# A decoder layer on one core: setup work moved among the first groups, and the order of tasks written anew

**Profile.** The page is one execution under the profiler, slowest core; times in us unless marked ns, Lnnn a source line. Parts: engine busy times, 40 slices in busy tenths (PEclk is TensorE's granted clock), DMA queues, the critical chain, the costliest instruction groups (busy, mean ns, idle before and its releaser), DMA issues.

```text
span 951.2 us, 21378 instructions
## 1 busy us (share of the span) xinstructions
PE 826.1 (87%) x7992; PEld 599.9 (63%) x7992; DVE 780.0 (82%) x2287; ACT 703.2 (74%) x1371; POOL 196.8 (21%) x237
## 2 busy tenths in 40 slices
PE   3279999999999999999999999999999999986432
PEld 2166776776767767776676776767767776744311
DVE  2165466989999999999999999999999999887745
ACT  1267768878788888888888888788888888754432
POOL 6100011212221212212131222222212212222121
PEclk9569999999999999999999999999999999997555
DMA  5112020202010111102020202010111102000000
GB/s 157 36 23 55 14 46 12 47 12 44 25 38 18 44 17 31 38 24 46 23 46 24 46 24 46 24 38 20 42 17 35 35 12 46 13 24 11 1 11 22
DMA packets 51300, 30.65 MB, mean 32 GB/s; under 512 B 40411, under 2 KB 42413, under 8 KB 50941
## 3 DMA queue, kind: packets, MB, share of 16 engines
q1 hardware_dynamic: 48844, 27.11, 12.4%
q10 hardware_dynamic: 2352, 2.18, 0.8%
HBM read 16.68 MB, written 4.19 MB: 22 GB/s over the span
## 4 chain that ended last, share of the span: by engine, by line
PE 51%; ACT 20%; DVE 16%; issue 7%; SPq 3%; POOL 1%; DMA 1%; ACTq 0%; POOLq 0%; DVEq 0%
PE pM L1228 8%; PE pP L1191 5%; ACT x L695 5%; PE pP L1193 4%; PE pP L1192 4%; DVE conv L887 3%; DVE fa L1046 3%; PE pDec L1218 3%; DVE fa L1044 2%; ACT L560 2%; PE pC L1249 2%; ACT fa L636 2%; PE pC L1334 2%; PE pA L1267 2%; PE pDec L1215 2%
## 5 line engine op out<-in xcount | busy, mean ns | idle before, releaser
L554 ACT ACTIVATE P<-pP 128x512 f32<-128x512 f32 x256 | 147.8, 597 | 32.9 <-PE pP L1193 30.1
L1191 PE MATMUL pP<-xn_hi,G_hi 128*128 128x256 f32 x512 | 158.8, 310 | 0.1
L1192 PE MATMUL pP<-xn_lo,G_hi 128*128 128x256 f32 x512 | 143.7, 281 | 0.0
L1193 PE MATMUL pP<-xn_hi,G_lo 128*128 128x256 f32 x512 | 143.6, 280 | 0.0
L1228 PE MATMUL pM<-P,xnT 128*64 128x512 f32 x512 | 133.7, 602 | 0.0
L1191 PEld LDWEIGHTS pP<-xn_hi,G_hi 128*128 128x128 f32 x512 | 97.4, 190 | 20.8 <-issue 13.0
L932 DVE TENSOR_TENSOR ML<-pM,Lm 128x512 f32<-128x512 f32 x128 | 87.6, 685 | 19.1 <-ACT Lm L560 10.1
L1192 PEld LDWEIGHTS pP<-xn_lo,G_hi 128*128 128x128 f32 x512 | 97.8, 191 | 1.4
L1193 PEld LDWEIGHTS pP<-xn_hi,G_lo 128*128 128x128 f32 x512 | 97.3, 190 | 0.0
L471 POOL TENSOR_TENSOR u<-u,fa 128x512 f32<-128x512 f32 x32 | 40.9, 1279 | 242.8 <-ACT u L641 242.8
L480 POOL TENSOR_TENSOR rs_c<-ve_c,half_pow 128x4 f32<-128x4 f32 x48 | 51.2, 1067 | 172.4 <-DVE nm_c L1018 102.4
(11 more groups left out here) (214 smaller groups left out, 2070.5 us busy)
## 6 DMA issues: line engine op xcount, KB each, us to landing
v_nat<-vT SPq DMA_DIRECT2D x256, 32.0 KB, 2.1
x_in<-in_x SPq DMA_DIRECT2D x16, 256.0 KB, 2.9
x_res<-in_x SPq DMA_DIRECT2D x16, 256.0 KB, 2.7
ctxT<-in_ctx_t SPq DMA_DIRECT2D x16, 256.0 KB, 3.0
out_x<-x SPq DMA_DIRECT2D x16, 256.0 KB, 2.0
P<-in_wc ACTq DMA_DIRECT2D x1, 1024.0 KB, 7.5
P<-in_wb SPq DMA_DIRECT2D x1, 1024.0 KB, 8.2
fa<-in_w_t ACTq DMA_DIRECT2D x1, 256.0 KB
```

What stands on the lines that cost most here:

```text
L554: act.activation(flat(P[:, half, 2 * pair:2 * pair + 2, :]), pP[k % 2][:, :], ACT.Copy)\
L1191: pe.matmul(dst, w_hi, x_hi, start=True, stop=False)
L1192: pe.matmul(dst, w_hi, x_lo, start=False, stop=False)
L1193: return pe.matmul(dst, w_lo, x_hi, start=False, stop=True)
```

**Starting point.**

| what | us |
|---|---|
| median of three runs (lowest, highest) | 953.85 (952.76, 954.5) |
| the profiled execution, its own time | 952.97 |
| its span, first to last instruction | 951.2 |
| TensorE busy (share of the span) | 826.1 (87%) |
| VectorE busy | 780.0 (82%) |
| ScalarE busy | 703.2 (74%) |
| GpSimd busy | 196.8 (21%) |
| mean granted clock of TensorE | 0.937 |

**Computes.**

```python
x = _layernorm(x + _L0_attn_ref(x, ...), axis=-1)
x = _layernorm(x + _L0_xattn_ref(x, ctx, ctx, mask, ...), axis=-1)
x = _layernorm(x + _L0_ffn_ref(x, w1, conv_w, conv_b, w2), axis=-1)
```

**Modification.** The loads are ordered anew. x comes first, then the first block's projection weights (`s_first`), then the head weights in two halves with a semaphore for each, then the other early loads, all on SP but for the identity and the C weights; the later loads all follow on SP. The setup becomes tasks: `head_products`, `head_high`, `head_low` (through the banks pDec, pM, pY, pD), `split_projections`, `rates`, `constants`, `memory_mask`, `weight_sums`, `weight_products` and `weights` stand between tasks of the first groups, and each waits only for what it uses (`decay(0, 0)`, `place_v(0)` and `place_cum(0)` for GpSimd's constants, `keys(0)` for the later weights). `rms_rsqrt(0)` comes on GpSimd ahead of most clearing of tiles. ML gets four buffers. `scales_spread` uses transposes in place of products with the identity. In the last batch the four `ffn_up` write four banks. Each engine's list is now three: `fill` (the first groups, written out), `body(g)` for g from 4 to 11, and `drain`; the orders differ from before. `mask_values` waits in addition for the attention scores of the batch before. Sizes are written as tables (SIZES, LATE) that hold 4 everywhere, so that slices such as `0:width(n)` are the same as before.

```diff
+ML_DEEP = 4
...
-        ML = sb("ML", [128, 2, 512])
+        ML = sb("ML", [128, ML_DEEP, 512])
...
+        first_loads = [(nw[:, :], norm_w), (wvg[:, 0:JJ, :], w_val), (wvg[:, JJ:2 * JJ, :], w_gate)]
...
+        def ffn_bank(d, c):
+            return (pD, pA, pP[0], pP[1])[c] if d == LATE_BATCHES - 1 else pD
...
-            sp.dma_start(wb_s, wb).then_inc(s_head, 16)
...
             load_x(0)
+            for dst, src in first_loads:
+                sp.dma_start(dst, src).then_inc(s_first, 16)
+            for i in range(2):
+                heads = slice(HH * i, HH * i + HH)
+                sp.dma_start(wb_s[:, heads, :], wb[:, heads, :]).then_inc(s_head[i], 16)
             sp.wait_ge(s_pool0, POOL_TILES)
-            for dst, src in loads[ON_ACT:]:
+            for dst, src in loads:
                 sp.dma_start(dst, src).then_inc(s_w, 16)
             load_x(1)
-            for dst, src in later_loads[ON_ACT:]:
+            for dst, src in later_loads:
                 sp.dma_start(dst, src).then_inc(s_later, 16)
...
+            pool.wait_ge(s_pool0, POOL_TILES)
+            rms_rsqrt(0)
             pool.memset(own_head[:, :, :], 0.0).then_inc(s_pool0, 1)
...
             pool.wait_ge(s_pool0, 11)
-            rms_rsqrt(0)
             pool.wait_ge(s_w, LOADED)
...
-            act.dma_start(wc_s, wc).then_inc(s_head, 16)
-            for dst, src in loads[:ON_ACT]:
-                act.dma_start(dst, src).then_inc(s_w, 16)
-            for dst, src in later_loads[:ON_ACT]:
-                act.dma_start(dst, src).then_inc(s_later, 16)
...
-            act.wait_ge(s_w, LOADED)
-            act.activation(neg_a[:, :], neg_a[:, :], ACT.Exp).then_inc(s_act0, 1)
-            act.wait_ge(s_pool0, POOL_SETUP)
+            act.dma_start(id_f[:, :], ident).then_inc(s_first, 16)
+            for i in range(2):
+                heads = slice(HH * i, HH * i + HH)
+                act.dma_start(wc_s[:, heads, :], wc[:, heads, :]).then_inc(s_head[i], 16)
...
             rms_apply(0)
-            act.wait_ge(s_dve0, DVE_FIRST)
+            act.wait_ge(s_first, FIRST_LOADED)
...
             def mask_values(c):
                 dve.wait_ge(m_loaded.sem, m_loaded.at(c, 16))
-                dve.tensor_scalar(m_rows[:, :], flat(m_in[:, :, :]), 0.0, MASKED, ALU.is_equal, ALU.mult)\
+                dve.wait_ge(c_mm.sem, c_mm.at(c - 1, C_SC))
...
-            pe.wait_ge(s_head, 32)
...
+            def head_products(b):
+                if b % 2 == 0:
+                    pe.wait_ge(s_head[b // 2], 32)
...
             def ffn_up(d, c):
-                d_turn(d, D_H + c)
...
+                if d < LATE_BATCHES - 1 or c == 0:
+                    d_turn(d, D_H + c)
+                elif c == 1:
+                    a_turn(BATCHES, A_XT)
+                else:
+                    pe.wait_ge(p_copied.sem, p_copied.at(BATCHES, 0))
+                weights, w, to = w1[:, 128 * c:128 * c + 128], late_width(d), ffn_bank(d, c)
...
-                    last = pe.matmul(bank(pD, t), us[:, t:t + 1].broadcast_to([128, 128]), id_f[:, :],
-                                     start=True, stop=True)
+                    last = pe.transpose(bank(pD, t), us[:, t:t + 1].broadcast_to([128, 128]), id_f[:, :])
```

More of the change, by code:

```diff
@@ L66, in at, with unit @@
     def at(self, group, events):
-        value = group * self.per + events
-        return max(value, 0) if isinstance(value, int) else value
+        return max(group * self.per + events, 0)
+    def unit(self, number):
+        if number < 0:
+            return 0
+        group = max(g for g in range(BATCHES) if FIRST_UNIT[g] <= number)
+        return self.at(group, per_unit(group) * (number - FIRST_UNIT[group] + 1))
 class Chain:
@@ L446, in body, with drain @@
                 store(g - 3)
-            iterations(sp, body)
-            sp.wait_ge(stored.sem, stored.at(NG - 1, 16))
+            def drain():
+                load_x(14)
+                load_c(12)
+                move_v(13)
+                store(9)
+                load_x(15)
+                load_c(13)
+                move_v(14)
+                store(10)
+                load_c(14)
+                move_v(15)
+                store(11)
+                load_c(15)
+                store(12)
+                store(13)
+                store(14)
+                store(15)
+            fill()
+            for g in range(4, 12):
+                body(g)
+            drain()
+            sp.wait_ge(stored.sem, stored.at(LATE_BATCHES - 1, 16))
         @block.gpsimd
@@ L799, in _, with stats @@
+            fill()
+            for g in range(4, 12):
+                body(g)
+            drain()
         @block.vector
         def _(dve):
-            def stats(chain, group, src, st, mv):
-                for t in range(T):
+            def stats(chain, group, tiles_in, src, st, mv):
+                for t in range(tiles_in):
                     last = dve.bn_stats(st[:, t, :], src[:, t, :])
@@ L1397, in ffn_down @@
                 d_turn(d, D_Y)
-                for t in range(T):
+                for t in range(LATE[d]):
                     for c in range(FB):
@@ new lines, in body @@
+            def body(g):
+                decay(g - 1, 5)
+                scores(g - 1, 4)
+                head_values(g - 1, 2)
+                head_values(g - 1, 3)
+                ffn_up(g - 3, 3)
+                head_pair(g, 0, 2)
+                head_pair(g, 0, 3)
+                x1_transposed(g - 2)
+                decay(g - 1, 6)
+                scores(g - 1, 5)
+                queries(g - 2)
+                project(g, A_GATE[1], 3)
+                head_pair(g, 0, 4)
+                attention_scores(g - 2)
+                scores(g - 1, 6)
+                head_values(g - 1, 4)
+                head_values(g - 1, 5)
+                head_pair(g, 0, 5)
+                maxima_transposed(g - 3)
+                weights_transposed(g - 2)
+                decay(g - 1, 7)
+                cum_transposed(g)
+                scores(g - 1, 7)
+                attend(g - 2)
+                head_pair(g, 0, 6)
+                scales_spread(g - 3)
+                head_pair(g, 0, 7)
+                v_transposed(g, 0)
+                decay(g, 0)
+                head_pair(g, 1, 0)
+                head_pair(g, 1, 1)
+                v_transposed(g, 1)
+                keys(g - 1)
+                decay(g, 1)
+                scores(g, 0)
+                head_values(g - 1, 6)
+                head_values(g - 1, 7)
+                x_transposed(g + 1)
+                context_values(g - 1)
+                head_pair(g, 1, 2)
+                ffn_down(g - 3)
+                decay(g, 2)
+                scores(g, 1)
+                project_dt(g + 1)
+                head_pair(g, 1, 3)
+                output_projection(g - 1)
+                project(g + 1, A_VAL[0], 0)
+                head_pair(g, 1, 4)
+                head_pair(g, 1, 5)
+                memory_scores(g - 1)
+                quantised_transposed(g - 2)
+                decay(g, 3)
+                scores(g, 2)
+                project(g + 1, A_VAL[1], 1)
+                ffn_up(g - 2, 0)
+                memory_values(g - 1)
+                head_values(g, 0)
+                head_values(g, 1)
+                head_pair(g, 1, 6)
+                ffn_up(g - 2, 1)
+                memory_read(g - 1)
+                head_pair(g, 1, 7)
+                decay(g, 4)
+                scores(g, 3)
+                cum_sums(g + 1)
+                ffn_up(g - 2, 2)
+                head_pair(g + 1, 0, 0)
+                head_pair(g + 1, 0, 1)
+                project(g + 1, A_GATE[0], 2)
```

2481 lines of the change are left out of this document (2030 added, 451 removed).

**Outcome.** Change in run time: -6.0%.

The changed kernel takes 896.02 us (median of 4 runs, 894.32 to 898.77), the kernel before 953.78 in the same session: a ratio of 0.9398, 95% interval 0.937 to 0.9426. Faster by some 58 us, where 909 (895 to 926) was forecast: the direction and most of the mechanisms were right, and the gain was larger than the sum, 1 us inside the range's lower end. The profiled execution took 894.32 us, its span 892.2, against 952.97 and 951.2.

What follows compares the result with a forecast made beforehand. The prediction took the start as a chain of waits and the middle as bound by TensorE. Start 22, periods 19.4 and end 2.9 us sum to 44.3, taken from 953.85: 909 us, range 895 to 926.

Steps and rivals of the forecast that it cites:

- The start: Setup and first groups: removing waits saves 25.7 us, less 1.8 and 2, so 22 us, bounds 15 to 27.
- I keep 25.5: From `project_dt(0)` to the first `decay(0, 0)`: the value convolution chain stays the same, so the stretch still takes 25.5 us.
- Two v transposes and the later weights' products: Start: work formerly done by the first `decay(0, 0)` now comes later, costing 1.8 us.
- `memory_mask` inside the first groups: Start: it holds ScalarE 3.3 us with other tasks queued behind; cost taken as 2 us, between 0 and 4.
- The periods: Thirteen whole periods: 0.45 us from the spread and 1.0 from the order each, about 19 us, bounds -7 to 25.
- TensorE is the bound, so 0.45 us a period is won: Whole periods: `scales_spread` by four transposes (0.44 us) in place of eight matmuls (0.89) shortens each period by 0.45 us.
- 3 us behind: Whole periods: VectorE, busy 47.68 of 50.86 us, was placed 3 us behind the bound TensorE.
- The end: Last FFN: four banks save 1.9 us and the cheaper last spread 1.0, together 2.9 us, bounds 1 to 6.
- New waits for old: Rival, periods: TensorE's three waits are replaced by others as large, so only 0.45 us a period; 922 us, chance 0.22.
- The slow start: Rival, start: TensorE's clock stays at 1.2 GHz longer or small loads land at 20.9; 913 to 916 us, chance 0.11.
- The spread does not get cheaper: Rival, `scales_spread`: the broadcast operand, not the mode, sets its time; 13 x 0.45 lost, 915 us, chance 0.04.
- The slower case: Rival, periods: `x_transposed(g + 1)` waits longer for the placing of v; 968 us at a 4 us wait, chance 0.05.

Runs made afterwards that it cites:

- e4: Changed kernel with `rms_apply(0)` again waiting for GpSimd's constants and `memory_mask` again ahead of `norm_weight(0)` on ScalarE: 923.29 us, ratio 0.9688.
- e12: Changed kernel with an earlier start (small loads and later loads reordered, `project_dt(0)` ahead of the head products) and `x1_shifted` moved from VectorE to GpSimd: 886.76 us.
- e5: Changed kernel with `scales_spread` done by products with the identity again, nothing else: 899.23 us, ratio 0.9448.
- e2: Kernel before with its own setup, spread and order up to iteration 3, then the changed kernel's order, with ML in four buffers: 938.02 us.
- e1: Changed kernel with every engine's tasks in the order of the kernel before, from period 4 to the end: 918.61 us, ratio 0.9636.
- e8: Changed kernel with more small loads first on ScalarE's queue, v_bd cleared earlier, and `project_dt(0)` and the first value product ahead of the head products: 892.66 us.
- e3: Changed kernel with `rms_apply(0)` waiting once more for GpSimd's decay constants: 911.74 us, ratio 0.9566.
- e7: Changed kernel with `x1_shifted`, one addition for each batch, moved from VectorE to GpSimd: 889.44 us, ratio 0.9345.
- e9: Changed kernel with the last FFN's four products through the single bank pD again: 898.18 us, ratio 0.9421.

**Why the prediction was right, and where it was short.**

**The start: 24.9 us to `project_dt(0)` where 25.7 was forecast, 29.5 to `project_dt(3)` where 22.** The timeline of the changed kernel, beside the earlier trace rows:

```profile
6.65 1.27 ACT L788 ACTIVATE xs<-x_in,rstd_a 128x128 f32<-128x128 f32 x4 [3.17 <-POOL rstd_a L591]
...
9.70 4.35 DVE L1537 CAST wvg_hi<-fa 128x512 fp32r<-128x512 f32 x1 [4.25 <-DMA fa<-in_w_gate]
...
18.38 0.43 PE L2433 MATMUL pA<-dtb_row,one_row 1*128 1x64 f32 x2 [2.63 <-DVE xn_lo L1597]
...
31.15 0.66 PE L2443 MATMUL pA<-ld,tri 128*128 128x64 f32 x2 [2.64 <-DVE conv L1604]
...
39.90 0.41 PE L2368 MATMUL pDec<-cum,own_head 128*128 128x64 bf16 x8
```

`project_dt(0)` came at 18.38 (forecast 17.5). The terms behind it were mis-sized. From there to `project_dt(3)` the prediction takes off 3.8 us (nothing up to `decay(0, 0)`, then 1.8 and 2), and the trace won 4.6 (113.71 to 109.12). e4 shows nearly the same without the sooner start: its `project_dt(0)` is 2.8 us later than the kernel before's, its `project_dt(3)` 1.4 sooner, so the new first lists won 4.3. "I keep 25.5" is the first term: to `decay(0, 0)` it took 21.5. All but 0.3 of the difference lies behind the sums (`cum_sums`), first before, then now:

```profile
56.35:68.74 12.39, 12.00 (x69) 10.92 (x70) 8.02 (x31) 7.58 (x14) 1.03 (x1) 0.74 0.26 37
31.15:39.90 8.75, 8.48 (x42) 7.39 (x43) 5.14 (x19) 4.11 (x8) 0.00 (x0) 0.67 0.40 53
```

TensorE is full in both, with 42 matmuls in place of 69: three of the eight head pairs ahead of `decay(0, 0)` now lie in the gaps of the value chain, and the two v transposes behind the decay. The prediction named both moves, but counted the first as nothing and the second as a loss. The clock is not the reason; it was lower there than before (0.67, 0.74). The other two terms, "Two v transposes and the later weights' products" and "`memory_mask` inside the first groups", can't be told apart from the rest: of the 28.8 us at `decay(0, 0)` 25.2 are left at `project_dt(1)`, and 28.5 are there again at `project_dt(2)`. While `memory_mask` held ScalarE TensorE was busy 3.92 of the 4.20 us from 59.9 to 64.1, so little of its 2 us shows.

The clock was low twice here, from 20 to 22 (0.50) and in these stages (columns as in the earlier trace rows):

```profile
28.00:30.00 2.00, 0.51 (x5) 0.30 (x3) 1.23 (x2) 2.00 (x4) 0.31 (x1) 1.00 0.14 20
30.00:32.00 2.00, 0.85 (x4) 0.88 (x5) 1.12 (x3) 1.27 (x3) 0.00 (x0) 0.51 0.39 53
...
36.00:38.00 2.00, 2.00 (x11) 1.79 (x12) 0.81 (x4) 1.00 (x3) 0.00 (x0) 0.79 0.38 52
38.00:40.00 2.00, 1.86 (x20) 1.56 (x18) 1.92 (x11) 1.39 (x3) 0.00 (x0) 1.00 0.51 57
```

After the hole that the value chain leaves (TensorE busy 0.51 of 2 us), it was at 1.2 GHz from 30 to 36 and at 2.4 GHz by 38. A like hole need not do it: in e12 TensorE was busy 0.59 of the 2 us from 24 to 26, and the clock read 1.00 there and up to `decay(0, 0)`. The rule that the prediction weighed (the Trainium skill, "TensorE: Matmul & The Clock Gate", section "HAM oscillation — how this bites in real kernels") fits the row of the changed kernel, but its 913 to 916 did not come: the old kernel spent the same stretch at the low clock until about 62.7 of its 43.25 to 68.74.

**The periods: 48.95 us where 49.4 was forecast, and for a partly wrong reason.** TensorE's idle time fell by 0.9 where 1.0 was forecast (1.53 to 0.63). The step that failed is "TensorE is the bound, so 0.45 us a period is won" by the spread. The transposes are as cheap as forecast, 0.35 us from start to start against 0.89:

```profile
509.07 0.60 PE L2571 MATMUL pD<-id_f,us 128*128 128x128 f32 x4
509.42 0.36 PE L2334 MATMUL pP<-xn_hi,G_hi 128*128 128x256 f32 x1
```

but in the new order they hardly matter (e5). VectorE's floor of about 49 sets the period, and the order alone reaches it (e2). The prediction set VectorE "3 us behind" by its busy time and left out its 1.4 us of own gaps. It also held TensorE's busy time for fixed work: with 495 matmuls a period it was 49.21 us in the old order (e1) and 48.32 in the new; why, no run shows. The sum carries the periods as 19.4, where 13 x 1.45 is 18.9.

**The end: 3.5 us in the last FFN where 2.9 was forecast, and 4.1 ahead of it, where one period's 1.45 was.** From `quantised_transposed(15)` to the end it took 39.3 us, now 35.8. The bias stands straight behind the tanh, and the last spread is half as long, as the earlier trace rows let expect:

```profile
862.57 0.63 ACT L846 ACTIVATE u<-fa 128x512 f32<-128x512 f32 x1 [1.59 <-DVE fa L1780]
863.11 0.76 ACT L841 ACTIVATE fa<-pA,fcb,fcw 128x512 f32<-128x512 f32 x1
...
876.35 1.11 PE L2571 MATMUL pD<-id_f,us 128*128 128x128 f32 x4 [1.20 <-DVE us L1804]
```

The rest lies in `drain` between the last `project_dt` and this chain, for which the prediction had no term; of these 4.1 us up to 2.6 can be chance, by the 175.25 to 177.84 above.

**The range.** The start's 29.5 us lie outside its own bounds (15 to 27). That 896 is still in the range is in part luck: the lower end adds up the best case of every part, and the measured time is 1 us above it.

**The rivals.** New waits for old came in part: 0.46 us a period in place of 1.44. The slow start did not come. "The spread does not get cheaper" was wrong on the spread itself, but in the new order it earned some 3 us, not 6. The slower case is refuted: TensorE's wait for the placing of v is gone from the list.

**What to carry to other kernels.**

Work out the floor of every engine near the bound, not of the busiest alone: its busy time and the gaps that no other engine ends. Here that held for VectorE, whose busy time the reorder moved by 0.3 us a period. TensorE's busy time was no floor: it stood above VectorE's 49.05 in the old profile (49.33) and fell by 0.9 with the order. Once one engine sits at its floor, a cut on another wins little. Follow a wait through the queues, too: behind a removed wait stands what the same late event holds up elsewhere, here a transfer on SP between two groups of loads.

**What the runs showed of the hardware.**

VectorE's first cast took 4.35 us (9.70 to 14.05) in the changed kernel, while GpSimd cleared tiles from 9.28 on:

```profile
9.28 3.56 POOL L621 MEMSET v_bd<- 128x2048 f32 x2
```

In e8, with that clearing moved to 1.05 us, the same cast took 0.42:

```profile
13.45 0.42 DVE L1542 CAST wvg_hi<-fa 128x512 fp32r<-128x512 f32 x1
```

The Trainium skill, page "SBUF — State Buffer", section "SBUF: two separate sides", calls the port that the two share an exclusive lock, held for a whole instruction. That one engine shuts out the other agrees with the two durations. But the cast outlasted several clearings, each of which started before the last had ended: in the seven traces with this order of clearing (the changed kernel, e1, e3, e4, e5, e7, e9) it began between 7.99 and 10.04 and ended 0.27 to 0.28 us after the last of them (13.78 in the changed kernel). It cost nothing in the changed kernel's chain, where `xn_lo` waited for ScalarE.

The granted clock reads 1.00 in the first 18 us of the changed kernel, yet the eight matmuls that start at 11.12 took 2.08 us and eight alike at 24.31 took 1.05. The trace's records of the clock begin at 16.4 us, and the column counts as full what no record covers. Ahead of that the pace of the matmuls is the better sign.
